# Packed query tiles and a block-diagonal key operand in two attention layers of a four-layer kernel

## The chip, the cores and the metric

The kernel runs on one core of a Trainium2 chip. The metric is the device time in microseconds (us). The core has TensorE (PE, with PEld for its weight loads), VectorE (DVE), ScalarE (ACT), GpSimd (POOL) and SyncE (SP, which issues the DMAs). They run their own instruction streams and wait for each other by semaphores.

## The reference

Four cross-attention layers are applied one after the other to `x` (16 batches of 128 tokens of 256 features), each with the same context `ctx_2048` (16 x 128 x 256). Layers 0 and 2 (and the two MLPs) stay as they are. The change touches layer 1 (16 heads of 16 features) and layer 3 (32 query heads of 8 features which share 8 key and value heads, four queries to one key). What they compute, in layer 3's notation:

```python
q = hidden_state @ Wq + bq                    # layer 1: of the layer-normed x
k = encoder_hidden_state @ Wk + bk
v = encoder_hidden_state @ Wv + bv
scores = jnp.einsum('bkgld,bksd->bkgls', q, k) * scale
scores = scores + encoder_attention_mask[:, :, None, :, :]
attn = jax.nn.softmax(scores, axis=-1)
out = jnp.einsum('bkgls,bksd->bkgld', attn, v)
out = out.transpose(0, 3, 1, 2, 4).reshape(b, l, H)
out = out @ Wo + bo
x = out + hidden_state                        # layer 3: then layer-normed, the output
```

## The kernel before

The program is a row of phases, with a barrier between them: layer 0, layer 1 (`heads_phase`, attention), its MLP, layer 2 (wide heads), its MLP, layer 3 (`heads_phase` again). `X` stays in SBUF all the time. Weights are loaded one phase ahead into `stage`; at the start of a phase ScalarE, VectorE and GpSimd split them into a rounded part and a remainder (`w[:, 0]`, `w[:, 1]`, L815, L896, L737).

`heads_phase` works on four groups of four batches (`TOK` = 512 tokens). Projections are `mm3` products (L37): three products of rounded parts and remainders, over two halves of the 256 features, so six matmuls of 512 columns for a query or key tile (L982). Before the change a tile holds four heads in slots of 32 partitions, so layer 1 has four query and four key tiles (`QT`, `KTILES`), and layer 3 eight query tiles and two key tiles. In layer 1 ScalarE empties such a tile with the bias (L799). In layer 3 a slot holds a rounded part, the remainder and a copy, so that one rounded product gives the 32-bit score: ScalarE makes `top` (L803) and `full` (L805), VectorE adds up `qk` (L852).

The scores of a pair of heads, for the four batches of the group, are eight matmuls of 128 columns into `psS` (L1028), two of them in different row groups of 32 partitions. A pair is a unit of the loop: eight score tiles of 128 x 128. Layer 1 has 8 units per group, layer 3 has 16. A unit then passes: VectorE scales and masks it into `s_sb` (L911) and takes the maximum (L915); GpSimd subtracts the maximum (L756); TensorE transposes the eight tiles into `psT` (L1052); ScalarE takes the exponential into `probs` (L840). For two units at once TensorE multiplies with the values into four column groups of `psO` (L1041; each value head has a column of ones for the sum), ScalarE copies out (L833), TensorE turns back into `psN` (L1061), VectorE divides into `att` (L877, L886).

All this is written out by hand as a software pipeline over `STEPS`. In a step s TensorE does the scores of unit s, the values (every other step), the transposes of unit s - 2, the turn back (every other step) and then the "uses" of the step; VectorE does mask and maximum of unit s, then evicts the uses of step s - 1, then divides; ScalarE evicts uses of step s - 1, copies `psO`, takes the exponential of unit s - 2. A use is a tile of other work that goes through one of two PSUM banks `psW` in turn: t (transposed input), q, k, v (projections), a (transposed attention) and o (output projection). The dictionary `when` gives the step of each use, relative to the first unit of its group; TensorE waits (`bank_free`, L958) until the use before the last one is emptied. `psS` is single: scores of unit s wait until unit s - 1 is masked (L1023). GpSimd also adds the output bias (L764) and, in layer 3, scales the output (L769, L775); VectorE does the layer norm (L500, L523; L942, L953).

## Time and profile before

| | us |
|---|---|
| median of 3 runs | 2179.26 |
| lowest, highest | 2178.9, 2185.3 |
| the profiled execution | 2174.59 |
| its span, first to last instruction | 2172.5 |
| TensorE busy over the span | 1943.9 (89%) |
| VectorE, ScalarE, GpSimd busy | 1143.7, 1196.2, 795.7 |
| mean granted TensorE clock | 0.965 of full speed |

The span holds all layers. Layer 1's attention lies between about 323 and 543 us, layer 3 between 1857 us and the end. Busy shares over the whole span say little about them, so the rows below are taken from these two stretches (and one from layer 0). A row of the timeline is a run of equal instructions: its start, its length up to the end of the last one, and in brackets how long the engine had been idle and who released it. A plain 32-bit matmul shows as two records, a rounded one (`fp32r` operands, also shown as f32) as one. L40 is the line of `mm3`, so a projection is recognised by its tiles.

### The profile page before, as it was taken

The page shows a single profiled execution, that of the slowest core. Times are in us where ns is not written, and L with a number is a line of the kernel's source. Part 1 is how long each engine was busy: PE and PEld are TensorE (multiplying, and loading weights), DVE is VectorE, ACT ScalarE, POOL GpSimd, SP SyncE. Part 2 cuts the span into 40 slices and gives each one's busy share as a digit, 9 for nine tenths or more (in the row PEclk, how much of TensorE's full clock was granted, in tenths as well). Part 3 has the DMA queues.
Part 4 walks back from the last instruction along what each step waited for, and adds up shares of the span by engine and source line. Part 5 has one row for each costly group of instructions (what it writes and reads, how often), then busy time and mean ns, then how long its engine had stood idle before and what let it go on. Part 6 is the DMA issues. An engine that isn't in the chain of part 4 may idle for free. (4 is left out here: it accounts for less than half of the span.)

```text
span 2172.5 us, 39437 instructions
## 1 busy us (share of the span) xinstructions
PE 1943.9 (89%) x15104; PEld 1634.7 (75%) x15104; DVE 1143.7 (53%) x2006; ACT 1196.2 (55%) x2511; POOL 795.7 (37%) x613
## 2 busy tenths in 40 slices
PE   6999976988794999999999999999999889788885
PEld 4666655777683888888888888888888768676774
DVE  5999975755651333333334433343433264477875
ACT  4888873433422656566656566666665442355553
POOL 1000003433214454444545445444543121345455
PEclk9999997999896999999999999999999989899998
DMA  2000002000104111212123122112121000100000
GB/s 100 24 23 24 24 18 85 22 20 1 61 0 171 49 69 54 93 68 98 49 78 117 59 88 78 69 69 78 69 78 40 1 33 0 57 17 25 21 11 20
DMA packets 34799, 111.93 MB, mean 52 GB/s; under 512 B 3520, under 2 KB 12736, under 8 KB 30016
## 3 DMA queue, kind: packets, MB, share of 16 engines
q1 hardware_dynamic: 34624, 109.52, 14.5%
q8 instruction: 119, 1.95, 0.4%
q14 instruction: 56, 0.46, 0.1%
HBM read 103.22 MB, written 6.29 MB: 50 GB/s over the span
## 5 line engine op out<-in xcount | busy, mean ns | idle before, releaser
L40 PE MATMUL l_psW<-l_hT,l_w 128*128 128x512 f32 x1056 | 295.8, 416 | 34.8 <-DVE l_attT L864 12.1
L1371 POOL TENSOR_TENSOR l_w<-stage,l_w 128x1024 fp32r<-128x1024 f32 x96 | 228.2, 2379 | 269.0 <-ACT l_w L1410 269.0
L1442 ACT ACTIVATE l_probs<-l_psS,l_peak 128x129 f32<-128x129 f32 x512 | 181.3, 367 | 178.8 <-DVE l_peak L1505 178.2
L756 POOL TENSOR_TENSOR l_s_sb<-l_s_sb,l_peak 128x1024 f32<-128x1024 f32 x96 | 183.3, 1910 | 249.1 <-DVE l_peak L915 249.1
L40 PE MATMUL l_psW<-l_cT,l_w 128*128 128x512 f32 x912 | 243.8, 403 | 2.1 <-DVE l_hT L848 2.1
L40 PEld LDWEIGHTS l_psW<-l_hT,l_w 128*128 128x128 f32 x1056 | 189.1, 192 | 72.9 <-DVE l_attT L864 13.3
L40 PE MATMUL l_psW<-l_w,l_cT 128*128 128x512 f32 (+2 forms) x960 | 234.3, 384 | 0.0
L1388 POOL TENSOR_TENSOR l_probs<-l_probs,l_rden 128x512 f32<-128x512 f32 x128 | 133.7, 1045 | 240.5 <-DVE l_rden L1508 240.2
L40 PE MATMUL l_psW<-l_w,l_attT 128*128 128x256 f32 x1728 | 212.5, 283 | 4.9 <-DVE l_attT L864 3.3
L40 PEld LDWEIGHTS l_psW<-l_w,l_attT 128*128 128x128 f32 x1728 | 210.2, 190 | 8.4 <-DVE l_attT L864 3.7
L40 PEld LDWEIGHTS l_psW<-l_cT,l_w 128*128 128x128 f32 x912 | 175.5, 193 | 45.2 <-DVE l_hT L848 3.1
L1535 DVE TENSOR_TENSOR l_v<-l_psW,l_vb 128x512 f32<-128x512 f32 x128 | 88.4, 691 | 182.5 <-PE l_psW L40 182.5
L911 DVE SCALAR_TENSOR_TENSOR l_s_sb<-l_psS,l_mask 128x1024 f32<-128x1024 f32 x96 | 117.4, 1222 | 120.3 <-PE l_psS L1028 83.6
L40 PEld LDWEIGHTS l_psW<-l_w,l_cT 128*128 128x128 f32 x960 | 158.5, 190 | 23.1
L1501 DVE SCALAR_TENSOR_TENSOR l_attT<-l_psA,l_cols,l_attT 128x512 fp32r<-128x512 f32 x128 | 96.1, 751 | 136.1 <-ACT l_attT L1429 136.1
L330 DVE TENSOR_REDUCE l_peak<-l_psS 128x4 f32<-128x1024 f32 x128 | 156.3, 1221 | 16.7 <-PE l_psS L420 16.4
L1461 ACT ACTIVATE l_probsT<-l_psT 128x512 f32<-128x512 f32 x128 | 79.0, 617 | 155.3 <-PE l_psT L1601 155.3
L1630 PEld LDWEIGHTS l_psA<-l_probsT,l_v 128*128 128x128 f32 x1024 | 126.4, 191 | 40.4 <-ACT l_probsT L1461 37.7
L840 ACT ACTIVATE l_probs<-l_psT 128x1024 f32<-128x1024 f32 x96 | 98.4, 1025 | 105.8 <-PE l_psT L1052 105.2
L1630 PE MATMUL l_psA<-l_probsT,l_v 128*128 128x128 f32 x1024 | 143.7, 283 | 12.0 <-ACT l_probsT L1461 10.3
L279 ACT ACTIVATE l_probs<-l_psT 128x1024 f32<-128x1024 f32 x128 | 131.0, 1023 | 30.6 <-PE l_psT L433 24.6
L1571 PE MATMUL l_psS<-l_k_t,l_q_t 128*128 128x129 f32 x1024 | 135.4, 274 | 0.0
(152 smaller groups left out, 3687.5 us busy)
## 6 DMA issues: line engine op xcount, KB each, us to landing
stage<-in_l_qkv SPq DMA_DIRECT2D x32, 1536.0 KB, 6.3
l_cT<-ctxT SPq DMA_DIRECT2D x16, 1024.0 KB, 5.9
l_raw_o<-in_l_o SPq DMA_DIRECT2D x32, 512.0 KB, 3.4
ctxT<-l_cT SPq DMA_DIRECT2D x16, 256.0 KB, 2.0
stage<-in_m_w SPq DMA_DIRECT2D x4, 1024.0 KB, 6.6
l_c_raw<-in_ctx SPq DMA_DIRECT2D x16, 128.0 KB, 2.4
l_vb<-in_l_vrows SPq DMA_DIRECT2D x8, 256.0 KB, 5.9
out<-l_y SPq DMA_DIRECT2D x4, 512.0 KB, 2.9
```

The lines of the kernel that those rows point to most:

```text
L40: ins = pe.matmul(out, lhs(a), rhs(b), start=first and n == 0, stop=last and n == len(terms) - 1)
L279: act.activation(probs[:, m:m + 2], psT[:, :, :].rearrange("p h (k q) -> p h k q", k=LB), ACT.Exp, scale=SCALE).then_inc(expd, 1)
L330: dve.tensor_reduce(peak[:, n % 2, 2 * half:2 * half + 2].rearrange("p h q -> p (h q)"), psS[:, :, :].rearrange("p h (q k) -> p (h q) k", ...
L756: pool.tensor_tensor(sc, sc, peak[:, s % RING].rearrange("p (n a) -> p n a", a=1) .to_broadcast([P, 2 * GROUP, P]), ALU.subtract).then_inc ...
L840: act.activation(probs[:, m:m + 2], psT[:, :, :], ACT.Exp).then_inc(expd, 1)
L911: dve.scalar_tensor_tensor(s_sb[:, s % RING], psS[:, :, :], SCALE, mask[:, G % 2].rearrange("p (a n) -> p a n", a=1) .to_broadcast([P, 2, ...
L1371: pool.tensor_tensor(w[:, p, 1, at], src, w[:, p, 0, at].bitcast(F32), ALU.subtract).then_inc(w_lo, 1)
L1388: pool.tensor_tensor(p, p, rden[:, s % 2].rearrange("p (b a) -> p b a", a=1) .to_broadcast([P, GROUP, P]), ALU.mult).then_inc(normed, 1)
L1442: ins = act.activation(probs[:, s % 2, b], psS[:, b, 0:KEYS], ACT.Exp, bias=peak[:, s % 2, b:b + 1], accum_out=den[:, s % 2, b:b + 1])
L1501: dve.scalar_tensor_tensor(attT[:, 1, c % QH], psA[:, :], col(c, C_EV), attT[:, 0, c % QH].bitcast(F32), ALU.add, ALU.subtract).then_inc(a ...
L1571: ins = pe.matmul(psS[:, b, 0:KEYS], q_t[:, s % 2, b * P:(b + 1) * P], k_t[:, s % 2, b], start=True, stop=True)
L1630: ins = pe.matmul(psA[:, b * P:(b + 1) * P], v[:, j % 2, b, i * P:(i + 1) * P], probsT[:, c % 2, b * P:(b + 1) * P], start=True, stop=True)
```

## The change

In layers 1 and 3 query and key projections are no longer padded to slots. A query tile is 128 of the 256 projected features as they are (8 heads of layer 1, 16 of layer 3), so both layers have two query tiles and two key tiles. A key tile is written `WIDE` = 32 / DH times (2 in layer 1, 4 in layer 3) into `k_t`, each time with all but one head of every 32 partitions set to zero (by scale and bias columns, `_pick` and `_picked`). A score matmul contracts 32 partitions, which hold two or four heads, against this operand, and gives the scores of these heads side by side: 256 columns in layer 1, 512 in layer 3. All of it is plain 32 bit; `top`, `full` and the add on VectorE go, and ScalarE alone empties queries and keys. In layer 3 the host repeats each key head's weights four times to match the query heads.

A unit is still eight score tiles, and there are as many as before. It now holds heads of two batches (layer 1) or of one batch (layer 3), so the values of layer 3 are four matmuls of 512 columns instead of 16 of 128. VectorE's order within a step (mask, maximum, evictions, division) is what it was.

`cT`, `v` and `att` get two buffers, the context of a group is loaded one group earlier, and `when` has a new table: the uses that were two to a step are spread over the steps, and v is projected before its group begins. In layer 3 the last layer norm begins one step later.

```diff
--- before.py
+++ after.py
...
-    H, DH, SLOT = (16, 16, 32) if first else (32, 8, 32)
+    H, DH = (16, 16) if first else (32, 8)
     KV = 16 if first else 8
-    QT, KTILES = (4, 4) if first else (8, 2)
-    NQD, PG = H // 4, H // 2
+    QT = D // P
+    WIDE = 32 // DH
+    UNIT = 8
+    EACH = UNIT // (2 * WIDE)
+    PG = H * GROUP // UNIT
+    NQD = PG // 2
     VC = KV * DH
     VB = TOK // VC if first else GROUP
+    NV_USES = GROUP // VB
     SCALE = float(DH) ** -0.5
-    NQ, NK, NV = 0, QT * P, (QT + KTILES) * P
+    NQ, NK, NV = 0, D, 2 * D
     NO = NV + VC
     NW = NO + D
-    C_MASK, C_BIAS, C_G, C_B = 0, 2, 2 + QT + KTILES, 2 + QT + KTILES + KT
+    C_PICK, C_Q = 0, WIDE
+    C_K = C_Q + QT
+    C_G = C_K + QT * WIDE
+    C_B = C_G + KT
     NC = C_B + KT
     R_V, R_O, R_G, R_B = 0, VC, VC + D, VC + 2 * D
     NR = VC + 3 * D
     RING = 3
     LAG = 2
     VALUES, TURN_OUT = 5, 6
-    PAIRS, QUADS = NG * PG, NG * NQD
+    UNITS, QUADS = NG * PG, NG * NQD
 
 
     if first:
-        when = {"q1": 0, "k1": 0, "q2": 2, "k2": 2, "q3": 4, "k3": 4, "q0": -2, "k0": -2, "t0": -7, "t1": -7,
-                "v0": 3, "v1": 3, "a0": PG + 5, "a1": PG + 5, "o0": PG + 7, "o1": PG + 7}
-        STATS, RSTD, NORM, ROUND = -10, -9, -8, -3
+        when = {"k1": 0, "q1": 1, "t0": -6, "t1": -5, "k0": -4, "v0": -3, "q0": -2, "v1": -1,
+                "a0": PG + 5, "a1": PG + 6, "o0": PG + 8, "o1": PG + 9}
+        STATS, RSTD, NORM, ROUND = -9, -8, -7, -4
     else:
-        when = {f"q{u}": 2 * u - 2 for u in range(QT - 1)}
-        when.update({"q7": 11, "t0": -4, "t1": -4, "k0": -3, "k1": 1, "v0": 3, "a0": PG + 5, "a1": PG + 5,
-                     "o0": PG + 7, "o1": PG + 7})
-        Y_STATS, Y_RSTD, Y_NORM, Y_SCALE, Y_SHIFT = PG + 9, PG + 10, PG + 11, PG + 12, PG + 13
+        when = {"k1": 2, "q1": 4, "k0": -9, "t0": -6, "t1": -5, "q0": -3, "v0": -1,
+                "a0": PG + 5, "a1": PG + 6, "o0": PG + 8, "o1": PG + 9}
+        Y_STATS, Y_RSTD, Y_NORM, Y_SCALE, Y_SHIFT = PG + 10, PG + 11, PG + 12, PG + 13, PG + 14
     BIASED = PG + 4
-    STEPS = range(-10, PAIRS + PG + 2)
+    STEPS = range(-10, UNITS + 16)
+
+    def unit(s):
+
+        G, r = divmod(s, PG)
+        if first:
+            return G, r // GROUP, r // 2 % 2 * 2, r % 2
+        return G, r // (2 * GROUP), r // 2 % GROUP, r % 2
...
-        full = None if first else t.sb("full", [P, 2, TOK])
-        top = None if first else t.sb("top", [P, 2, TOK], F32R)
-        qk = t.sb("qk", [P, QT + KTILES, TOK], F32 if first else F32R)
-        v = t.sb("v", [P, GROUP, KV, 32])
-        s_sb = t.sb("s_sb", [P, RING, 2, TOK])
-        peak = t.sb("peak", [P, RING, 2 * GROUP])
-        probs = t.sb("probs", [P, 8, TOK])
+        q_t = t.sb("q_t", [P, QT, TOK])
+        k_t = t.sb("k_t", [P, QT, GROUP, WIDE, P])
+        v = t.sb("v", [P, 2, GROUP, KV, 32])
+        s_sb = t.sb("s_sb", [P, RING, UNIT, P])
+        peak = t.sb("peak", [P, RING, UNIT])
+        probs = t.sb("probs", [P, 4, UNIT * P])
         o_sb = t.sb("o_sb", [P, 2, TOK])
-        rden = t.sb("rden", [P, NQD, GROUP, 4])
-        att = t.sb("att", [P, GROUP, D])
+        rden = t.sb("rden", [P, NQD, 16])
+        att = t.sb("att", [P, 2, GROUP, D])
...
             load_mask(0)
+            load(1)
             load_mask(1)
             if ahead:
                 for sem in (w_lo, w_lo_pool):
                     sp.wait_ge(sem, 1)
                 stage.load(sp, ahead)
             for G in range(1, NG):
-                sp.wait_ge(v_sum, G * (GROUP // VB))
-                sp.wait_ge(k_sum, G * KTILES)
-                load(G)
+                if G + 1 < NG:
+                    sp.wait_ge(v_sum, G * NV_USES)
+                    sp.wait_ge(k_sum, G * QT)
+                    load(G + 1)
                 if G >= 2:
...
-                if 0 <= s < PAIRS:
+                if 0 <= s < UNITS:
                     pool.wait_ge(peaked, s + 1)
-                    sc = s_sb[:, s % RING].rearrange("p h (b k) -> p (h b) k", b=GROUP)
-                    pool.tensor_tensor(sc, sc, peak[:, s % RING].rearrange("p (n a) -> p n a", a=1)
-                                       .to_broadcast([P, 2 * GROUP, P]), ALU.subtract).then_inc(eased, 1)
+                    pool.tensor_tensor(s_sb[:, s % RING], s_sb[:, s % RING],
+                                       peak[:, s % RING].rearrange("p (n a) -> p n a", a=1)
+                                       .to_broadcast([P, UNIT, P]), ALU.subtract).then_inc(eased, 1)
...
-                    u, j = (n, 0) if kind == "q" else (QT + n, 1)
-                    bias = cols[:, C_BIAS + u:C_BIAS + u + 1]
-                    at = ready[kind, n, G]
-                    act.wait_ge(q_sum if kind == "q" else k_sum, G * (QT if kind == "q" else KTILES) + n + 1)
-                    if first:
-                        if G > 0:
-                            act.wait_ge(scored, (G - 1) * PG + 2 * n + 2)
-                        act.activation(qk[:, u], ps[:, :], ACT.Identity, bias=bias).then_inc(stacked, 1)
+                    act.wait_ge(q_sum if kind == "q" else k_sum, G * QT + n + 1)
+                    if G > 0:
+                        act.wait_ge(scored, (G - 1) * PG + (n + 1) * (PG // QT))
+                    if kind == "q":
+                        act.activation(q_t[:, n], ps[:, :], ACT.Identity, bias=cols[:, C_Q + n:C_Q + n + 1])\
+                            .then_inc(q_set, 1)
                     else:
-                        if at > 2:
-                            act.wait_ge(stacked, at - 2)
-                        act.activation(top[:, at % 2], ps[:, :], ACT.Identity, bias=bias).then_inc(topped, 1)
-                        act.wait_ge(topped, at)
-                        act.activation(full[:, at % 2], top[:, at % 2].bitcast(F32), ACT.Identity, bias=bias,
-                                       scale=cols[:, C_MASK + j:C_MASK + j + 1]).then_inc(biased, 1)
+                        for i in range(WIDE):
+                            at = C_K + n * WIDE + i
+                            act.activation(k_t[:, n, :, i], ps[:, :].rearrange("p (b k) -> p b k", b=GROUP),
+                                           ACT.Identity, bias=cols[:, at:at + 1],
+                                           scale=cols[:, C_PICK + i:C_PICK + i + 1]).then_inc(k_set, 1)
...
-                elif kind in "qk" and not first:
-                    at = ready[kind, n, G]
-                    dve.wait_ge(biased, at)
-                    dve.tensor_tensor(qk[:, n if kind == "q" else QT + n], ps[:, :], full[:, at % 2], ALU.add)\
-                        .then_inc(stacked, 1)
                 elif kind == "v":
-                    dve.wait_ge(v_sum, G * (GROUP // VB) + n + 1)
-                    if G > 0:
-                        dve.wait_ge(pved, G * NQD)
-                    dve.tensor_tensor(v[:, n * VB:(n + 1) * VB, :, 0:DH],
+                    dve.wait_ge(v_sum, G * NV_USES + n + 1)
+                    if G >= 2:
+                        dve.wait_ge(pved, (G - 1) * NQD)
+                    dve.tensor_tensor(v[:, G % 2, n * VB:(n + 1) * VB, :, 0:DH],
...
-                    dve.scalar_tensor_tensor(s_sb[:, s % RING], psS[:, :, :], SCALE,
-                                             mask[:, G % 2].rearrange("p (a n) -> p a n", a=1)
-                                             .to_broadcast([P, 2, TOK]), ALU.mult, ALU.add).then_inc(masked, 1)
+                    dve.scalar_tensor_tensor(s_sb[:, s % RING].rearrange("p (h e) k -> p h (e k)", e=EACH), psS[:, :, :].rearrange("p i (a n) -> p (i a) n", a=WIDE), SCALE,
+                                             mask[:, G % 2, b * P:(b + EACH) * P].rearrange("p (a n) -> p a n", a=1)
+                                             .to_broadcast([P, 2 * WIDE, EACH * P]), ALU.mult, ALU.add).then_inc(masked, 1)
+                if 0 <= s < UNITS:
                     dve.wait_ge(masked, s + 1)
-                    dve.tensor_reduce(peak[:, s % RING], s_sb[:, s % RING].rearrange("p h (b k) -> p (h b) k", b=GROUP),
-                                      AX.X, ALU.max).then_inc(peaked, 1)
+                    dve.tensor_reduce(peak[:, s % RING], s_sb[:, s % RING], AX.X, ALU.max).then_inc(peaked, 1)
...
-                if kind in "qk":
-                    pe.wait_ge(stacked, ready[kind, n, G])
+                if kind == "q":
+                    pe.wait_ge(q_set, G * QT + n + 1)
+                elif kind == "k":
+                    pe.wait_ge(k_set, (G * QT + n + 1) * WIDE)
                 elif kind == "v":
-                    pe.wait_ge(v_set, G * (GROUP // VB) + n + 1)
+                    pe.wait_ge(v_set, G * NV_USES + n + 1)
...
-                if 0 <= s < PAIRS:
-                    G, r = divmod(s, PG)
-                    qt, half = divmod(r, 2)
-                    kt = qt if first else qt // 4
-                    pe.wait_ge(stacked, max(ready["q", qt, G], ready["k", kt, G]))
+                if 0 <= s < UNITS:
+                    G, tile, b, half = unit(s)
+                    pe.wait_ge(q_set, G * QT + tile + 1)
+                    pe.wait_ge(k_set, (G * QT + tile + 1) * WIDE)
                     if s >= 1:
                         pe.wait_ge(masked, s)
-                    for b in range(GROUP):
-                        at = slice(b * P, (b + 1) * P)
+                    for e in range(EACH):
+                        at = slice((b + e) * P, (b + e + 1) * P)
                         for i in range(2):
-                            slot = slice((2 * half + i) * SLOT, (2 * half + i + 1) * SLOT)
-                            ins = pe.matmul(psS[:, i, at], qk[slot, qt, at], qk[slot, QT + kt, at],
+                            slot = slice((2 * half + i) * 32, (2 * half + i + 1) * 32)
+                            out = psS[:, i].rearrange("p (a e k) -> p a e k", a=WIDE, e=EACH)
+                            ins = pe.matmul(out[:, :, e], q_t[slot, tile, at], k_t[slot, tile, b + e],
                                             start=True, stop=True)
                     ins.then_inc(scored, 1)
                 n = quad_at(s, VALUES)
                 if n is not None:
+                    G, tile, b, _ = unit(2 * n)
                     pe.wait_ge(expd, 2 * n + 2)
-                    pe.wait_ge(v_set, (n // NQD + 1) * (GROUP // VB))
+                    pe.wait_ge(v_set, (G + 1) * NV_USES)
                     if n >= 1:
                         pe.wait_ge(o_out, n)
-                    for b in range(GROUP):
-                        at = slice(b * P, (b + 1) * P)
-                        for m in range(4):
-                            head = 4 * (n % NQD) + m if first else 4 * (n % NQD // 4) + m
-                            ins = pe.matmul(psO[32 * m:32 * m + 32, at], v[:, b, head, :],
-                                            probs[:, (4 * n + m) % 8, at], start=True, stop=True)
+                    if first:
+                        for e in range(2):
+                            for j in range(2):
+                                for m in range(4):
+                                    at = slice((2 * e + j) * P, (2 * e + j + 1) * P)
+                                    ins = pe.matmul(psO[32 * m:32 * m + 32, at], v[:, G % 2, b + e, 8 * tile + 4 * j + m, :],
+                                                    probs[:, (2 * n + j) % 4, (2 * m + e) * P:(2 * m + e + 1) * P],
+                                                    start=True, stop=True)
+                    else:
+                        for i in range(4):
+                            ins = pe.matmul(psO[32 * i:32 * i + 32, :], v[:, G % 2, b, 4 * tile + i, :],
+                                            probs[:, (2 * n + i // 2) % 4, i % 2 * TOK:(i % 2 + 1) * TOK],
+                                            start=True, stop=True)
                     ins.then_inc(pved, 1)
                 u = s - LAG
-                if 0 <= u < PAIRS:
+                if 0 <= u < UNITS:
                     pe.wait_ge(eased, u + 1)
                     if u >= 1:
                         pe.wait_ge(expd, u)
-                    for i in range(2):
-                        for b in range(GROUP):
-                            at = slice(b * P, (b + 1) * P)
-                            ins = pe.transpose(psT[:, i, at], s_sb[:, u % RING, i, at], ident[:, :])
+                    for h in range(UNIT):
...
+def _pick(dh):
+
+    import numpy as np
+    return np.equal.outer(np.arange(P) % 32 // dh, np.arange(32 // dh)).astype(np.float32)
+
+
+def _picked(bias, dh):
+
+    import numpy as np
+    keep = _pick(dh) > 0
+    return np.concatenate([np.where(keep, part[:, None], np.float32(0)) for part in bias.reshape(-1, P)], axis=1)
...
-    quads = [[(4 * kt + s) * 4 + m for s in range(4)] for kt in range(2) for m in range(4)]
-    kheads = [range(4 * kt, 4 * kt + 4) for kt in range(2)]
-    w = np.concatenate([_stack_heads(g["Wq"], q, 8, 32) for q in quads]
-                       + [_stack_heads(g["Wk"], k, 8, 32) for k in kheads] + [g["Wv"], g["Wo"]], axis=1)
-    cols = [_lo_rows(32, 8, 1), _lo_rows(32, 8, 2)]
-    cols += [_stack_heads(g["bq"][None], q, 8, 32).T for q in quads]
-    cols += [_stack_heads(g["bk"][None], k, 8, 32).T for k in kheads]
-    cols += [_per_tile(g["gamma"]), _per_tile(g["beta"])]
+    at = [8 * h + d for h in range(8) for m in range(4) for d in range(8)]
+    w = np.concatenate([g["Wq"], g["Wk"][:, at], g["Wv"], g["Wo"]], axis=1)
+    cols = [_pick(8), _per_tile(g["bq"]), _picked(g["bk"][at], 8), _per_tile(g["gamma"]), _per_tile(g["beta"])]
...
```

## Rows read from the trace of the kernel before

**Rows 1.** Timeline of VectorE, masks: start, us, engine, line, operation, out<-in, idle before it.
```profile
348.04 1.22 DVE L911 SCALAR_TENSOR_TENSOR l_s_sb<-l_psS,l_mask 128x1024 f32<-128x1024 f32 x1 [6.03 <-PE l_psS L1028]
...
486.76 1.22 DVE L911 SCALAR_TENSOR_TENSOR l_s_sb<-l_psS,l_mask 128x1024 f32<-128x1024 f32 x1 [3.46 <-PE l_psS L1028]
...
525.84 1.21 DVE L911 SCALAR_TENSOR_TENSOR l_s_sb<-l_psS,l_mask 128x1024 f32<-128x1024 f32 x1
...
1875.15 1.23 DVE L911 SCALAR_TENSOR_TENSOR l_s_sb<-l_psS,l_mask 128x1024 f32<-128x1024 f32 x1 [0.83 <-PE l_psS L1028]
...
2078.77 1.22 DVE L911 SCALAR_TENSOR_TENSOR l_s_sb<-l_psS,l_mask 128x1024 f32<-128x1024 f32 x1 [0.81 <-issue]
...
2141.61 1.22 DVE L911 SCALAR_TENSOR_TENSOR l_s_sb<-l_psS,l_mask 128x1024 f32<-128x1024 f32 x1
```

**Rows 2.** Busy time in one stretch of layer 3: PE, PEld, DVE, ACT, POOL.
```profile
1990.00:2061.00 71.00, 61.35 (x670) 51.02 (x668) 56.31 (x78) 38.32 (x49) 38.52 (x21) 0.98 0.09 27
```

**Rows 3.** Timeline of TensorE in layer 1, one unit and its neighbours.
```profile
431.91 3.06 PE L40 MATMUL l_psW<-l_w,l_attT 128*128 128x256 f32 x24
...
440.80 1.56 PE L40 MATMUL l_psW<-l_cT,l_w 128*128 128x512 f32 x6
442.28 1.16 PE L1028 MATMUL l_psS<-l_qk 32*128 32x128 f32 x16
443.37 1.08 PE L1041 MATMUL l_psO<-l_probs,l_v 128*32 128x128 f32 x32
444.38 1.09 PE L1052 MATMUL l_psT<-ident,l_s_sb 128*128 128x128 f32 x8
```

**Rows 4.** Timeline of TensorE in layer 3, one unit and its query tile.
```profile
2014.17 0.66 PE L1028 MATMUL l_psS<-l_qk 32*128 32x128 f32 x8
2014.76 1.09 PE L1052 MATMUL l_psT<-ident,l_s_sb 128*128 128x128 f32 x8
2015.69 0.60 PE L1061 MATMUL l_psN<-ident,l_o_sb 128*128 128x128 f32 x4
2016.04 1.65 PE L40 MATMUL l_psW<-l_hT,l_w 128*128 128x512 f32 x6
2017.62 0.66 PE L1028 MATMUL l_psS<-l_qk 32*128 32x128 f32 x8
```

**Rows 5.** Waits of TensorE, 324 to 544 us: us in total, times, longest.
```profile
PE l_psW L40 <- DVE l_attT L864: 8.5, 3, 3.4
PE l_psW L40 <- DVE l_v L858: 7.5, 4, 2.2
...
PE l_psW L40 <- DVE X L870: 3.6, 2, 1.8
```

**Rows 6.** Waits of TensorE, 1857 to 2172 us.
```profile
PE l_psS L1028 <- DVE l_qk L852: 14.7, 11, 2.3
...
PE l_psW L980 <- DVE l_qk L852: 7.2, 3, 2.9
PE l_psW L40 <- DVE l_attT L864: 7.0, 4, 1.8
PE l_psW L40 <- DVE l_xb L870: 5.3, 3, 1.8
```

**Rows 7.** Instruction groups, 1919 to 2132 us: line, count, busy us, mean ns.
```profile
L915 DVE TENSOR_REDUCE l_peak<-l_s_sb 128x8 f32<-128x1024 f32 x48 | 58.6, 1220 | 1.6
...
L805 ACT ACTIVATE l_full<-l_top,l_cols 128x512 f32<-128x512 f32 x31 | 25.3, 817 | 1.0
...
L852 DVE TENSOR_TENSOR l_qk<-l_psW,l_full 128x512 fp32r<-128x512 f32 x30 | 20.4, 681 | 0.0
...
L953 DVE TENSOR_SCALAR l_yn<-l_xb,l_y_mean_var,l_y_root 128x256 f32<-128x256 f32 x11 | 7.4, 731 | 0.0
```

**Rows 8.** Timeline of TensorE: layer 0's values; 20 ns of layer 1's scores.
```profile
305.25 1.07 PE L447 MATMUL l_psO<-l_probs,l_v 128*32 128x256 f32 x16
...
428.96 0.38 PE L1028 MATMUL l_psS<-l_qk 32*128 32x128 f32 x2
```

70 lines of the change are left out of this document (33 added, 37 removed).

## Prediction

> **What bounds the kernel now.** Only the two `heads_phase` layers change, so I read their two stretches and nothing else. First the mask starts on VectorE: one mask per unit of eight score tiles, so the distance between masks is the pace [rows 1]. Layer 1 goes from 348.04 to 525.84 (177.8 us for 31 steps), layer 3 from 1875.15 to 2141.61 (266.5 us for 63 steps). The fourth group begins at 486.76 and at 2078.77, so the first three groups take 138.7 and 203.6 us, and what is left of the last one 39.1 and 62.8.
>
> Then the engines of a stretch one group long in layer 3 [rows 2]: of 71 us TensorE is busy 61.35, VectorE 56.31, ScalarE 38.32, GpSimd 38.52. Two engines are close to full, so I count TensorE's work, start to next start, so that pipeline tails are not counted twice. In layer 1 [rows 3] a unit's scores take 1.09 (442.28 to 443.37), the values 1.01, a query or key tile 1.48 (440.80 to 442.28), an output projection for a group 3.0 (24 matmuls; the value projection also has 24 matmuls and gets the same 3.0). In layer 3 [rows 4] scores take 0.59, eight transposes 0.93, the turn back of four outputs 0.35, a query tile 1.58 (2016.04 to 2017.62).
>
> A group of layer 1 is then 8 x 1.09 + 8 x 0.93 + 4 x 1.01 + 4 x 0.35 + 8 x 1.48 + 6.0 (v, o) + 1.9 (t and a, 16 transposes) = 41.2 us. Layer 3: 16 x 0.59 + 16 x 0.93 + 8 x 1.01 + 8 x 0.35 + 10 x 1.58 + 6.0 + 1.9 = 58.9. Three groups, without the 3.9 of an earlier group's a and o, are 119.7 and 172.8. TensorE's idle is 138.7 - 119.7 = **19.0** and 203.6 - 172.8 = **30.8 us**.
>
> The waits say where it goes. Layer 1 [rows 5]: 8.5 + 7.5 + 3.6 = 19.6 us for a PSUM bank that VectorE has still to empty (attT, v, X). Layer 3 [rows 6]: 14.7 + 7.2 for the query and key tiles that VectorE adds up (L852), 7.0 + 5.3 for banks. All are one pattern: VectorE takes mask and maximum (1.22 each [rows 1, 7]) before it empties the bank that TensorE wants in the same step.
>
> **The change part by part.**
>
> *Projections.* Layer 1 drops 4 of 8 query/key tiles per group, 4 x 1.48 = 5.9 us; layer 3 drops 6 of 10, 6 x 1.58 = 9.5 us. This is on the path, since TensorE sets the pace.
>
> *Scores.* Each unit still writes 1024 columns. Layer 1 had eight plain calls of 128 columns and gets four of 256. Each plain call shows as two records: 16 records in 1.16 us [rows 3], and a slice of 20 ns catches two of them under way [rows 8], so two row groups run abreast: eight rounds of 128. In layer 0, 16 records of 256 columns, four abreast, are four rounds of 256 and take 1.07 [rows 8]. Equal round x columns, equal time. After, layer 1 has four rounds of 256 and layer 3 two of 512, so I take 1.06 for both: layer 1 -0.03 x 8 = -0.2 per group, layer 3 +0.47 x 16 = +7.5. Bounds for layer 3: 0.59 as now, and about 2.0 if nothing runs abreast (a rival below); the row nearest in kind is layer 1's 1.09.
>
> Here a rule speaks against the change. The Trainium skill, "FP8 and Floating Point Precision", section "TensorE Precision Notes", says that a true 32-bit product makes four passes through the array; four times 0.59 would be 2.36 per unit and would put the sum beyond the time before. The layer-1 rows decide for me: the same 1024 columns, already plain, cost 1.09.
>
> *Values.* Layer 3: 16 plain calls of 128 columns become four of 512, again 1024 round-columns: 1.01 to about 1.06, +0.4 per group. Layer 1's calls stay.
>
> So TensorE's group is 41.2 - 5.9 - 0.2 = **35.1** in layer 1, and 58.9 - 9.5 + 7.5 + 0.4 = **57.3** in layer 3: layer 3 hardly gains work time, it must gain from waits.
>
> *Evictions.* In layer 3 VectorE loses ten adds of 0.68 a group [rows 7], so its 56.3 becomes 49.5, below TensorE's 57.3. ScalarE has 20 passes for ten tiles and gets 2 + 8 for four; they cost nothing while its 38 of 71 us leaves room. But a key tile now occupies ScalarE for four passes (2.8 to 3.3, by the 0.82 of L805 [rows 7]) ahead of the exponential, and the next transposes wait for that: about 1.0 per group for k1; k0 is covered by the output projection.
>
> *Schedule and double buffers.* In layer 3 the users of the two banks are now spread so that the next user of a bank that VectorE empties comes two steps later; the 34.2 us of waits [rows 6] lose their cause. What is late next is VectorE in the steps with statistics and normalisation: the four normalisations cost 4 x 0.731 = 2.9 [rows 7], the statistics about 2 (an estimate out of the rest of VectorE's 49.5), each on top of some 3.0, while TensorE has only 2.3 to 2.8 there and can be one mask ahead. I put 5.7 on each of groups 1 and 2, and 0.6 elsewhere. Three groups: 3 x (1.0 + 0.6) + 2 x 5.7 = 16 us idle, between 0 and the 30.8 of now. In layer 1 one bad pair stays: v0 is issued in step 5 and q0, which takes the same bank, in step 6. Score to mask 1.1 + mask and maximum 2.44 + eviction 0.68 is 4.2 after the step's start, TensorE is there at 1.06 + 0.93 + 0.35 = 2.3: 1.9 us. v1 to o0 costs 0.4 likewise, VectorE's layer norm some 0.7. That is 3 per group, 9 for three groups, between 0 and 19.
>
> The sum, first mask to last:
> - Layer 1, three groups: 3 x 35.1 - 3.9 + 9 = 110.4, against 138.7: **-28.3**. Rest: seven units 18.3, k1 and q1 3.0, a and o 3.9, idle 2 = 27.2 against 39.1: **-11.9** (the next group's work isn't there any more, and its own v is done earlier).
> - Layer 3, three groups: 3 x 57.3 - 3.9 + 16 = 184.0, against 203.6: **-19.6**. Rest: fifteen units 40.2, k1 and q1 3.2, a and o 3.9, idle 6 = 53.3 against 62.8: **-9.5**.
> - Ends: v0 and v1 now stand on TensorE ahead of the first scores, +1 in layer 1 and +1.5 in layer 3 (its k0 also waits for the context load; the weight split there is half as long, so -2 to +4). The output's last scaling moves a step later on GpSimd: +1.2. The second context load is queued on SP behind the first mask, so it delays nobody at the start: 0, at worst one load.
>
> Together -28.3 - 11.9 - 19.6 - 9.5 + 3.7 = **-65.6 us**. The profiled execution took 2174.6 with a span of 2172.5, 4.7 under the median; from it I get 2109, from the median of 2179.3 **2114 us**.
>
> **The rivals.**
> 1. *The idle stays.* Only work is saved, and the same 19.0 and 30.8 us come back as other waits of the same pattern, since VectorE still takes mask and maximum first. Each of the four groups gives 6.1 in layer 1 and 1.6 in layer 3, the ends +3.7: -24.4 - 6.4 + 3.7 = -27, 2152 us. For: the pattern is kept. Against: the pairs that share a bank lie further apart, and L852 is gone.
> 2. *The idle goes.* No waits but the tails: 9 + 2 + 16 + 6 = 33 us more, 2081 us. Against: VectorE's load is lumpy.
> 3. *The calls don't run abreast.* With 256 or 512 columns the second row group waits until the first is through: eight records of 256 or four of 512 in line, about 2.0 per unit by twice the 1.07 of [rows 8], +0.95 on 32 + 64 units = +91 us: **2205 us, slower**. It decides from a score time of 1.06 + 65.6/96 = 1.74 us. Against it: both rows that show abreast calls, at 128 and at 256 columns.
> 4. *It does nothing to the pace.* VectorE is what really paces both layers. In layer 1 it was busy far less than TensorE, and in layer 3 its ten adds go, so I give that little: within 0.3% of before.
>
> **How the numbers follow.** Forecast as worked out (2085 to 2135): 0.64. Rival 1: 0.20. Rival 2: 0.08. Rival 3: 0.06. Rival 4: 0.02. The bounds: idle at zero gives 2081, idle as now 2152. The range that leaves out 2 in 10 is 2085 to 2148. About 0.3% (6.5 us) is what this kernel's measurement can tell from no change. Forecast and the first two rivals are all faster than that: 0.92; the fourth is same: 0.02; the third slower: 0.06.
>
> **What would show it.** Scores in layer 3 at about 1.05 us a unit with four records, and 1.05 with eight in layer 1, show the abreast step right; about 2 shows rival 3. Mask to mask from the first to the last should take about 138 in layer 1 and 237 in layer 3. No wait of scores for a query or key tile should be left in the waits, one wait of a projection for v about 1.9 long per group in layer 1, and in layer 3 the longest steps should be those where VectorE normalises. If TensorE's idle in three groups is near 19 and 31 again, rival 1 is right. I am most likely wrong in the idle, which is judged step by step and not read from a row.

## The result, and the profile after

The changed kernel takes 2109.82 us (median of 4 runs, 2107.25 to 2117.09) against 2179.08 for the kernel before, timed beside it (median of 4 runs): a ratio of 0.9689, interval 0.965 to 0.9728. Forecast were 2114, between 2085 and 2148. The profiled execution took 2110.29 with a span of 2108.2, against 2174.59 and 2172.5 before.

The masks on VectorE after the change, in the columns of [rows 1] (the mask is now L918). The first three lines are layer 1 (first mask, first of the fourth group, last), the others layer 3:

```profile
346.82 1.23 DVE L918 SCALAR_TENSOR_TENSOR l_s_sb<-l_psS,l_mask 128x1024 f32<-128x1024 f32 x1 [1.75 <-PE l_psS L1037]
...
456.32 1.23 DVE L918 SCALAR_TENSOR_TENSOR l_s_sb<-l_psS,l_mask 128x1024 f32<-128x1024 f32 x1 [1.46 <-issue]
...
484.25 1.22 DVE L918 SCALAR_TENSOR_TENSOR l_s_sb<-l_psS,l_mask 128x1024 f32<-128x1024 f32 x1
...
1838.72 1.23 DVE L918 SCALAR_TENSOR_TENSOR l_s_sb<-l_psS,l_mask 128x1024 f32<-128x1024 f32 x1 [10.14 <-PE l_psS L1037]
...
2022.20 1.22 DVE L918 SCALAR_TENSOR_TENSOR l_s_sb<-l_psS,l_mask 128x1024 f32<-128x1024 f32 x1 [2.93 <-PE l_psS L1037]
...
2076.12 1.22 DVE L918 SCALAR_TENSOR_TENSOR l_s_sb<-l_psS,l_mask 128x1024 f32<-128x1024 f32 x1
```

These starts cut the execution into stretches, in us; "start" is from a phase's first instruction to its first mask:

| | before | after | difference | forecast |
|---|---|---|---|---|
| layer 1, start | 25.0 | 23.6 | -1.4 | +1 |
| layer 1, first mask to last | 177.8 | 137.4 | -40.4 | -40.2 |
| last mask to the MLP | 17.9 | 19.4 | +1.5 | 0 |
| MLP, layer 2, MLP (untouched) | 1313.4 | 1308.6 | -4.8 | 0 |
| layer 3, start | 18.0 | 26.5 | +8.5 | +1.5 |
| layer 3, first mask to last | 266.5 | 237.4 | -29.1 | -29.1 |
| last mask to the end | 30.8 | 32.0 | +1.2 | +1.2 |

The two long stretches came out as long as forecast; the ends did not. The untouched layers' -4.8 is chance: over the twelve profiled executions of this study that stretch lies between 1307.8 and 1315.2, whatever the kernel.

TensorE's waits after, in the columns of [rows 5] and [rows 6], the larger ones; the first three lines are layer 1 (320 to 502 us), the others layer 3 (1820 to 2110 us), where those for the context (`ctxT`) and for `l_k_t` fall into the start:

```profile
PE l_psS L1037 <- DVE l_s_sb L918: 5.3, 6, 1.7
PE l_psW L40 <- DVE l_v L863: 3.0, 5, 0.8
PE l_psW L40 <- DVE l_attT L869: 1.7, 1, 1.7
...
PE l_psS L1037 <- DVE l_s_sb L918: 11.3, 11, 2.0
PE l_psW L40 <- DMA l_cT<-ctxT: 9.1, 1, 9.1
PE l_psT L1067 <- POOL l_s_sb L768: 3.2, 2, 1.6
PE l_psW L989 <- ACT l_k_t L814: 2.1, 1, 2.1
PE l_psW L40 <- DVE l_attT L869: 1.7, 1, 1.7
```

The 19.6 us of bank waits of layer 1 are 4.7 now, and of the 34.2 of layer 3 only 1.7 for attT are left (beside 1.5 for hT, not shown). What is left is the wait of scores for the mask. One group of layer 3, in the columns of [rows 2]:

```profile
1961.00:2022.00 61.00, 58.11 (x378) 34.85 (x376) 49.81 (x67) 29.74 (x38) 38.53 (x22) 1.00 0.05 14
```

TensorE is busy 58.1 of 61 us, where it was 61.35 of 71; VectorE has 49.8 (49.5 was forecast). Units on TensorE, which answer [rows 3, 4] (layer 1 first, then layer 3):

```profile
436.79 1.13 PE L1037 MATMUL l_psS<-l_k_t,l_q_t 32*128 32x256 f32 x8
437.85 1.08 PE L1052 MATMUL l_psO<-l_probs,l_v 128*32 128x128 f32 x32
...
1969.85 1.13 PE L1037 MATMUL l_psS<-l_k_t,l_q_t 32*128 32x512 f32 x4
1970.91 1.06 PE L1057 MATMUL l_psO<-l_probs,l_v 128*32 128x512 f32 x8
1971.91 1.09 PE L1067 MATMUL l_psT<-ident,l_s_sb 128*128 128x128 f32 x8
```

From start to next start, scores take 1.06 in both layers (436.79 to 437.85, 1969.85 to 1970.91), and layer 3's values 1.00. The scores have eight and four records, four calls of 256 and two of 512 columns, as the forecast said they would show.

### The profile page after: what moved, and what is told of

The parts are those of the page before. It is cut to its first block and busy times, and to the rows that moved or that the text cites. A ratio compares the mean times of both kernels' runs of the same rounds, so it can differ in the third digit from the quotient of the medians.

```text
span 2108.2 us, 36265 instructions
## 1 busy us (share of the span) xinstructions
PE 1912.9 (91%) x13584; PEld 1544.5 (73%) x13584; DVE 1121.8 (53%) x1966; ACT 1154.7 (55%) x2463; POOL 795.2 (38%) x613
## 5 line engine op out<-in xcount | busy, mean ns | idle before, releaser
L1457 ACT ACTIVATE l_probs<-l_psS,l_peak 128x129 f32<-128x129 f32 x512 | 181.3, 367 | 178.8 <-DVE l_peak L1520 178.2
L40 PE MATMUL l_psW<-l_hT,l_w 128*128 128x512 f32 x864 | 239.8, 413 | 6.1 <-DVE l_v L863 2.0
L40 PE MATMUL l_psW<-l_w,l_cT 128*128 128x512 f32 (+2 forms) x960 | 238.9, 389 | 0.0
L40 PE MATMUL l_psW<-l_cT,l_w 128*128 128x512 f32 x864 | 230.6, 403 | 9.1 <-DMA l_cT<-ctxT 9.1
L40 PEld LDWEIGHTS l_psW<-l_cT,l_w 128*128 128x128 f32 x864 | 164.2, 192 | 48.6 <-issue 9.6
L40 PEld LDWEIGHTS l_psW<-l_w,l_cT 128*128 128x128 f32 x960 | 162.8, 195 | 23.9
L40 PEld LDWEIGHTS l_psW<-l_hT,l_w 128*128 128x128 f32 x864 | 153.3, 191 | 35.1 <-DVE l_hT L555 4.2
L918 DVE SCALAR_TENSOR_TENSOR l_s_sb<-l_psS,l_mask 128x1024 f32<-128x1024 f32 x96 | 117.3, 1222 | 76.2 <-PE l_psS L1037 63.6
L1645 PEld LDWEIGHTS l_psA<-l_probsT,l_v 128*128 128x128 f32 x1024 | 126.4, 191 | 40.4 <-ACT l_probsT L1476 37.8
L1645 PE MATMUL l_psA<-l_probsT,l_v 128*128 128x128 f32 x1024 | 143.7, 283 | 12.0 <-ACT l_probsT L1476 10.3
L1067 PEld LDWEIGHTS l_psT<-ident,l_s_sb 128*128 128x128 f32 x768 | 86.2, 145 | 68.0 <-issue 53.5
```

The lines of the kernel that those rows point to most:

```text
L40: ins = pe.matmul(out, lhs(a), rhs(b), start=first and n == 0, stop=last and n == len(terms) - 1)
L918: dve.scalar_tensor_tensor(s_sb[:, s % RING].rearrange("p (h e) k -> p h (e k)", e=EACH), psS[:, :, :].rearrange("p i (a n) -> p (i a) n", ...
L1067: ins = pe.transpose(psT[:, h // 4, h % 4 * P:(h % 4 + 1) * P], s_sb[:, u % RING, h], ident[:, :])
L1457: ins = act.activation(probs[:, s % 2, b], psS[:, b, 0:KEYS], ACT.Exp, bias=peak[:, s % 2, b:b + 1], accum_out=den[:, s % 2, b:b + 1])
L1645: ins = pe.matmul(psA[:, b * P:(b + 1) * P], v[:, j % 2, b, i * P:(i + 1) * P], probsT[:, c % 2, b * P:(b + 1) * P], start=True, stop=True)
```

## The experiments

All but one (evictions ahead of the maximum, in the kernel before) edit the changed kernel. Ratios are against the kernel before, timed beside each of them. The changed kernel's stretches, for comparison: layer 1 137.4, layer 3 237.4, start of layer 3 26.5.

**Packing without the new schedule.** The two tables of uses are clumped as they were before, or nearly so: in layer 3 the q and k of a tile now share a step, which they did not before, and in layer 1 t0 and t1 keep a step each. Packing and double buffers stay.

```diff
-        when = {"k1": 0, "q1": 1, "t0": -6, "t1": -5, "k0": -4, "v0": -3, "q0": -2, "v1": -1,
-                "a0": PG + 5, "a1": PG + 6, "o0": PG + 8, "o1": PG + 9}
+        when = {"q1": 0, "k1": 0, "q0": -2, "k0": -2, "t0": -6, "t1": -5,
+                "v0": 3, "v1": 3, "a0": PG + 5, "a1": PG + 5, "o0": PG + 7, "o1": PG + 7}
...
-        when = {"k1": 2, "q1": 4, "k0": -9, "t0": -6, "t1": -5, "q0": -3, "v0": -1,
-                "a0": PG + 5, "a1": PG + 6, "o0": PG + 8, "o1": PG + 9}
+        when = {"q1": 0, "k1": 0, "q0": -2, "k0": -2, "t0": -4, "t1": -4,
+                "v0": 3, "a0": PG + 5, "a1": PG + 5, "o0": PG + 7, "o1": PG + 7}
```

> The changed kernel with packed tiles and double buffers, but with the uses clumped in the steps that they had before (two to a step, v in step 3 of its own group). Theory (packing removes work, the spread schedule removes waits, both count): from the first mask to the last, layer 1 grows from 137.4 to 143 to 152 us and layer 3 from 237.4 to 242 to 260; the start of layer 3 gets shorter, since v and the early k0 no longer stand ahead of the first scores. Rival A (packing is the whole gain, the schedule nothing): both stretches stay within 3 us. Rival B (the schedule is the gain): layer 1 back above 165, layer 3 above 258.

Measured: 2149.84 us, ratio 0.9874 (0.9858 to 0.9891). In the profiled execution, the slowest of the four with 2154.11, layer 1 takes 166.6 and layer 3 254.1. Packing with double buffers gives 11.2 of layer 1's 40.4 and 12.4 of layer 3's 29.1; the table gives 29.2 and 16.7. In layer 1 that is more than I expected of the table: 166.6 is beyond the 165 that was to be the sign of rival B. Part of the reason is in TensorE's busy time and clock from the first mask to the last, in the columns of [rows 2] (the clock is the third number from the end). Two lines are of this kernel, layer 1 and layer 3, and two of the changed kernel:

```profile
349.12:515.72 166.60, 145.52 (x1263) 115.37 (x1263) 114.93 (x144) 63.27 (x82) 69.13 (x38) 0.89 0.05 15
1864.26:2118.39 254.13, 241.01 (x1392) 144.64 (x1396) 190.19 (x242) 110.11 (x138) 138.49 (x76) 0.90 0.05 15
...
346.82:484.25 137.43, 128.41 (x1232) 101.41 (x1231) 116.80 (x142) 62.60 (x81) 68.82 (x38) 0.96 0.05 18
1838.72:2076.12 237.40, 224.49 (x1369) 130.81 (x1372) 189.02 (x243) 108.87 (x137) 138.31 (x76) 0.95 0.05 16
```

The granted clock is at half for 37.5 and 51.8 us of this kernel's two stretches, for 10.2 and 25.1 us of the changed kernel's and for 13.7 and 13.5 us of those before. A unit's scores take nearly twice as long there (a row of 2.08 instead of 1.13), so I estimate the price of the half clock as half of TensorE's busy time under it. What is left of the busy time is the work at full clock:

| us, first mask to last | work at full clock | price of half clock (estimate) | TensorE idle |
|---|---|---|---|
| layer 1, before | 150.9 | 6.8 | 20.1 |
| layer 1, clumped table | 127.7 | 17.8 | 21.1 |
| layer 1, changed | 123.6 | 4.8 | 9.0 |
| layer 3, before | 223.7 | 6.7 | 36.1 |
| layer 3, clumped table | 215.1 | 25.9 | 13.1 |
| layer 3, changed | 213.3 | 11.2 | 12.9 |

So packing takes away 23.2 and 8.6 us of work, and in layer 3 also 23.0 us of idle time, but with the clumped table the half clock costs 11.0 and 19.2 us more than before. Of the 45.9 us that the table gives, 27.7 are a lower price of the half clock, 12.3 are idle time (nearly all of it in layer 1), and 5.9 are work that now lies outside of the stretches (as I read it, the first group's v, which stands ahead of the first mask). The lower clock is not chance: over the whole execution it is 0.948 to 0.954 in the four runs with the clumped table and 0.958 to 0.963 in the eight of the changed kernel. Why the clumped table brings it no run here separates. From the kernel before to the changed one the clock nearly cancels: the two stretches' 69.5 us are 37.7 of work and 34.3 of idle time saved, with 2.5 more for the half clock.

Where idle time arises in layer 1 is shown by the timelines of TensorE and VectorE in this kernel; the number in brackets is the idle time before:

```profile
428.10 1.23 DVE L918 SCALAR_TENSOR_TENSOR l_s_sb<-l_psS,l_mask 128x1024 f32<-128x1024 f32 x1 [3.51 <-PE l_psS L1037]
...
441.34 1.23 DVE L918 SCALAR_TENSOR_TENSOR l_s_sb<-l_psS,l_mask 128x1024 f32<-128x1024 f32 x1 [3.02 <-PE l_psS L1037]
...
443.74 2.96 DVE L523 TENSOR_SCALAR l_ln_xn<-X,l_ln_mean_var,l_ln_rstd 128x256 f32<-128x256 f32 x4
...
447.98 1.13 PE L1037 MATMUL l_psS<-l_k_t,l_q_t 32*128 32x256 f32 x8 [0.90 <-DVE l_s_sb L918]
```

After a step with two uses VectorE has stood idle for 3.0 to 3.5 us, waiting for TensorE; in the next step, which has four transposes as its only use while VectorE normalises, TensorE waits for the mask. The scores are one mask ahead at most, so I take it that a step costs about what its slower engine needs, and a group the sum of these maxima, not the larger of two sums. That is an argument from these rows; the runs show that layer 1's idle time stays at 21 us under the clumped table and falls to 9 under the spread one.

**Scores twice.** The same score matmul is written two times, in layer 3 and, in another run, in layer 1; the result of the second is the same.

```diff
-                    for e in range(EACH):
+                    for e in [e for e in range(EACH) for _ in range(1 if first else 2)]:
```

> The changed kernel, with layer 3's score matmuls issued twice into the same place (the second overwrites the first with the same numbers): eight records instead of four in each of 64 units. Theory (TensorE sets the pace, the score takes about 1.05 us a unit): +55 to +67 us, nearly all of it between the first and the last mask of layer 3. Rival (VectorE sets the pace, TensorE has slack): +25 us or less.

> The changed kernel with layer 1's score matmuls issued twice into the same place, 16 records instead of 8 in each of 32 units: 0.86 us more of TensorE per unit. Theory (TensorE sets the pace in layer 1 in most steps, VectorE in some): 16 to 27 us more between the first and the last mask of layer 1. Rival (VectorE sets it): 10 us more or less.

Measured: layer 3 goes from 237.4 to 280.4, +43.0 (fewer than the 55 expected, far more than the rival's 25), in one profiled execution of 2151.11 us. What was added is in TensorE's timeline of this run:

```profile
1961.14 1.99 PE L1037 MATMUL l_psS<-l_k_t,l_q_t 32*128 32x512 f32 x8 [0.37 <-DVE l_s_sb L918]
1963.06 1.09 PE L1067 MATMUL l_psT<-ident,l_s_sb 128*128 128x128 f32 x8
```

From start to next start 1.92 instead of 1.06: 0.86 a unit, 13.8 a group, 54 over the 63 steps. The first group is longer by 14.2 (57.8 to 72.0), the next two, 72.1 each, by about 11 over the 60.9 and 61.4 of the changed kernel's second execution (last experiment). Layer 1 goes from 137.4 to 156.9 (2131.91 us in all), +19.5 of 27 us added (31 x 0.87). Three quarters of the added work show. Divided as above, layer 3 has 53.6 us of work more, 7.4 less of idle time and 3.2 less for the half clock; layer 1 has 26.2, 1.9 and 4.8. At an equal clock 46.2 and 24.3 us of the added work would show, so TensorE paces most steps of both layers. The rest goes into idle time that it had.

**Half a maximum.** The maximum is taken over half of the keys, so the values subtracted are not the whole row's maximum; VectorE has 0.53 us less to do per unit (1.22 to 0.69), some 53 us in both layers.

```diff
-                    dve.tensor_reduce(peak[:, s % RING], s_sb[:, s % RING], AX.X, ALU.max).then_inc(peaked, 1)
+                    dve.tensor_reduce(peak[:, s % RING], s_sb[:, s % RING, :, 0:P // 2], AX.X, ALU.max).then_inc(peaked, 1)
```

> The changed kernel, but VectorE takes the maximum over 64 of the 128 keys of each score tile (any shift gives the same softmax as long as nothing overflows), so VectorE loses about 0.55 us in each of 96 units, 53 us in all. Theory (TensorE sets the pace, VectorE only in the steps where it normalises): 3 to 15 us faster. Rival (VectorE sets the pace): 35 us faster or more.

Measured: 2093.5 us, ratio 0.9612 (0.9589 to 0.9635). Layer 1 -8.3, layer 3 -5.1 of 53 us taken away. Of a microsecond added on TensorE about 0.77 shows (62.5 of 81), of one taken off VectorE about 0.25 (13.4 of 53). Here too the clock has a part: from layer 1's first mask to its last it is at full (1.00) in this run, as in the one with layer 1's scores twice, where it was 0.96 in the changed kernel. Divided as above, 7.4 of the 13.4 us are a lower price of the half clock (4.8 in layer 1, 2.6 in layer 3) and 4.9 less idle time of TensorE. An addition and a removal need not be priced alike, but both say the same: TensorE sets the pace of most steps, and VectorE's own part is small.

**A shorter start of layer 3.** k0 goes after t0 and t1, v0 after the first scores.

```diff
-        when = {"k1": 2, "q1": 4, "k0": -9, "t0": -6, "t1": -5, "q0": -3, "v0": -1,
+        when = {"v0": 1, "k1": 2, "q1": 4, "t0": -6, "t1": -5, "k0": -4, "q0": -3,
```

> The changed kernel with layer 3's k0 moved from step -9 to step -4 and v0 from step -1 to step 1. Theory (the 26.5 us from the start of layer 3 to its first mask are the wait of k0 for the context load, of t1 for k0's bank and v0 ahead of the scores): the start shrinks by 7 to 10 us; in the groups k0 now fills a step in which VectorE normalises, 1 to 3 us more off; v0 comes back as 2.8 us in the first group: 6 to 11 us faster in all. Rival (the start is bound by the weight split or the load whatever the order): within 2 us.

What it was meant to mend is in the timeline of the changed kernel, TensorE and ScalarE at layer 3's start (the phase begins at 1812.22):

```profile
1820.27 2.90 PE L40 MATMUL l_psW<-l_cT,l_w 128*128 128x512 f32 x6 [9.06 <-DMA l_cT<-ctxT]
1823.27 2.78 ACT L814 ACTIVATE l_k_t<-l_psW,l_cols 128x512 f32<-128x512 f32 x4 [9.34 <-PE l_psW L40]
1826.10 1.12 PE L989 MATMUL l_psW<-ident,X 128*128 128x128 f32 x4 [2.08 <-ACT l_k_t L814]
...
1831.42 5.16 PE L40 MATMUL l_psW<-l_w,l_cT 128*128 128x64 f32 x24
1836.51 2.08 PE L1037 MATMUL l_psS<-l_k_t,l_q_t 32*128 32x512 f32 x4
```

k0 waits first of all for the context load, the second transposes behind it wait for k0's bank and its four passes on ScalarE, and v0 stands ahead of the first scores; all of it at half the clock, so v0 takes 5.16 and the scores 2.08, a row that has 1.13 at full clock. Measured: the start falls from 26.5 to 16.2, TensorE's wait for the context from 9.1 to 2.6. Of the 10.3 us layer 3's stretch gives back 2.6 (v0 now lies inside it, and the last group has a stretch at half clock). In the profiled execution 6.0 more are lost in parts that this edit leaves alone, before layer 3 begins; I take that for chance. The median is 2107.05, ratio 0.9676 (0.9659 to 0.9693), against 0.9689 for the change: the cause of the start is shown, the gain of the whole isn't.

**Evictions ahead of the maximum**, in the kernel before and in the changed one. The lines of the kernel before:

```diff
                                              .to_broadcast([P, 2, TOK]), ALU.mult, ALU.add).then_inc(masked, 1)
+                for args in uses_at(s - 1):
+                    use(*args)
+                if 0 <= s < PAIRS:
                     dve.wait_ge(masked, s + 1)
...
                                       AX.X, ALU.max).then_inc(peaked, 1)
-                for args in uses_at(s - 1):
-                    use(*args)
```

> The kernel before, with VectorE's order in a step turned: mask, evictions, maximum instead of mask, maximum, evictions. Nothing else. My reading of the waits before was that TensorE stands because VectorE empties a bank only after mask and maximum. Theory: each of the 9 such waits in layer 1 and of the 24 in layer 3 shrinks by up to the 1.2 us of a maximum: 10 to 35 us faster, on the first-to-last mask of both layers. Rival (the maximum is then late by as much, and the subtraction, the transposes and the mask behind it with it): within 6 us, or slower.

> The changed kernel with the same turn of VectorE's order: mask, evictions, maximum. Theory (hardly a wait for a bank is left, 3.0 us in layer 1 and 1.7 in layer 3, and the maximum comes later): between 4 us faster and 8 us slower. Rival (the order still sets the pace): 10 us faster or more.

Measured in the kernel before: 2146.96 us, ratio 0.9894 (0.9854 to 0.9935); layer 1 -11.6, layer 3 -17.2. TensorE's waits in it, layer 1 and then layer 3, answer [rows 5, 6]:

```profile
PE l_psW L40 <- DVE l_attT L864: 6.0, 3, 2.2
PE l_psW L40 <- DVE l_v L858: 2.5, 4, 1.0
PE l_psW L40 <- DVE X L870: 1.0, 2, 0.5
...
PE l_psW L981 <- DVE l_qk L852: 4.9, 2, 2.5
PE l_psW L40 <- DVE l_attT L864: 3.2, 4, 1.7
PE l_psS L1029 <- DVE l_qk L852: 2.7, 2, 2.4
PE l_psW L40 <- DVE l_xb L870: 1.5, 3, 0.5
```

19.6 became 9.5 and 34.2 became 12.3: the waits of before did stand behind the maximum, as I read them. In the changed kernel the same turn gives -3.1 in layer 1 and nothing in layer 3 (2107.04 us, ratio 0.9698, 0.9668 to 0.9728, beside 0.9689): the new table had already taken their cause away.

**The normalisation on ScalarE.** With the shorter start, the four normalisations of layer 3's output go from VectorE to ScalarE (the shift is made on GpSimd).

```diff
+                G = None if first else group_at(s, Y_NORM)
+                if G is not None:
+                    act.wait_ge(y_off_set, G + 1)
...
+                    for b in range(GROUP):
+                        act.activation(yn[:, b], xb[:, b], ACT.Identity, bias=y_off[:, b:b + 1],
+                                       scale=y_root[:, b:b + 1]).then_inc(y_normed, 1)
...
-                        for b in range(GROUP):
-                            dve.tensor_scalar(yn[:, b], xb[:, b], y_mean_var[:, b, 0:1], y_root[:, b:b + 1],
-                                              ALU.subtract, ALU.mult).then_inc(y_normed, 1)
```

> The kernel with the short start of layer 3 (k0 at step -4, v0 at step 1), and in addition the normalisation of the last layer norm moved from VectorE to ScalarE (four passes per group, with two small operations more on GpSimd). VectorE loses 4 x 0.4 to 0.7 us per group in the step where scores wait for a mask for up to 2.0 us. Theory (the uneven load of VectorE is what is left as idle in layer 3): 4 to 10 us faster than the short start alone, from first to last mask of layer 3 in groups 1 to 3. Rival (TensorE's work alone sets the pace by now): within 2 us.

Measured: 2102.52 us, ratio 0.9676 (0.9646 to 0.9705), where the shorter start alone has the same ratio. Layer 3's stretch is 237.6 against 240.0, and the two groups in which I had put the cost don't gain: 61.2 and 61.2, with the normalisation on VectorE 61.2 and 60.7. That says less about the normalisation than I meant it to. With the shorter start k0 fills the step in which VectorE normalises, and the wait behind the normalisation, 0.94 a group in the changed kernel, is gone in both kernels; what stays in both is a wait of 1.2 behind the statistics. Expected were 4 to 10 us; the rival, at most 2, is nearer.

**Again, and both small mends together.** The changed kernel once more, and beside it the shorter start with evictions first in layer 1 alone.

```diff
+                if first:
+                    for args in uses_at(s - 1):
+                        use(*args)
...
-                for args in uses_at(s - 1):
-                    use(*args)
+                if not first:
+                    for args in uses_at(s - 1):
+                        use(*args)
```

> The changed kernel as it is, beside the next one on the same chip, and a second profile of it. Every theory: ratio to the kernel before 0.965 to 0.973. The layers that the change leaves alone should show by how much one execution differs from another: the stretch between layer 1 and layer 3 took 1313.4 us in the profile of before and 1308.6 in that of the changed kernel. Theory (those 4.8 us are chance): it comes out anywhere between 1308 and 1314. Rival (the change makes the untouched layers faster): 1308 to 1309 again.

> The changed kernel with layer 3's short start (k0 at step -4, v0 at step 1) and, in layer 1 alone, VectorE's order mask, evictions, maximum. Theory (the two gains of single runs, 7 us from layer 3's start to its last mask and 3 us in layer 1, add up): 5 to 11 us faster than the changed kernel of the same call. Rival (what is saved there is lost again to a lower granted clock or to chance): within 3 us.

Measured: the changed kernel 2109.32, ratio 0.9726 (0.9689 to 0.9763); with both mends 2101.99 (2098.0 to 2105.27), ratio 0.9679 (0.9644 to 0.9714). Apart from half a maximum, which leaves work out, that is the lowest median here, beside the 2102.52 of the normalisation on ScalarE. The intervals overlap, so the 7.3 us between the medians are likely, not shown. Second stretches of the changed kernel: layer 1 137.4, layer 3 235.4, start of layer 3 24.2.

## Why the prediction was right, and where it was not

**Score and value times: right.** 1.06 in both layers, as taken, 1.00 for layer 3's values (about 1.06 was taken). Rival 3, the calls in line at 2.0, is out. The rule of the Trainium skill, "FP8 and Floating Point Precision", section "TensorE Precision Notes", that a true 32-bit product makes four passes, would have made 2.36 of 0.59. A plain unit shows two records per call and 1.8 times the time of a rounded one; no run here separates the passes inside a record.

**VectorE's load: right.** 49.8 in a group of 61, 49.5 forecast.

**The stretches: right in size, partly for another reason.** Layer 1: three groups 109.5 (110.4 forecast), rest 27.9 (27.2). Layer 3: three groups 183.5 (184.0), rest 53.9 (53.3). Three terms inside were wrong:
- v0 to q0 in layer 1 was to cost 1.9 a group. The row for v is 3.0 over five waits, none longer than 0.8.
- k1's four passes on ScalarE were to cost 1.0 a group. The transposes that wait for the exponential behind it lose 0.9 in layer 3's stretch altogether, in four waits of at most 0.2.
- Statistics and normalisation on VectorE were to cost 5.7 on the second and third groups each. They cost 2.6, of 2.9 us of idle time, as three waits of scores for the mask in just these steps. In the third group they are (the first line is the statistics, the fourth the normalisation, the others are scores):

```profile
2001.19 1.39 DVE L949 BATCH_NORM_STATS2 l_y_stat<-l_xb 128x6 f32<-128x256 f32 x4
...
2004.24 1.13 PE L1037 MATMUL l_psS<-l_k_t,l_q_t 32*128 32x512 f32 x4 [1.23 <-DVE l_s_sb L918]
...
2007.22 1.13 PE L1037 MATMUL l_psS<-l_k_t,l_q_t 32*128 32x512 f32 x4 [0.39 <-DVE l_s_sb L918]
...
2009.33 2.09 DVE L960 TENSOR_SCALAR l_yn<-l_xb,l_y_mean_var,l_y_root 128x256 f32<-128x256 f32 x4
...
2012.70 1.13 PE L1037 MATMUL l_psS<-l_k_t,l_q_t 32*128 32x512 f32 x4 [0.94 <-DVE l_s_sb L918]
```

The groups take 64.8 and 60.9, in the second execution 60.9 and 61.4; the 64.8 includes 10.2 us at half clock (1894.6 to 1904.8).

So the waits stand where I put them, at about half the size, and layer 3's size was right partly by luck. For its three groups 168 us of work (3 x 57.3 - 3.9) and 16 idle were forecast; divided as above, the 183.5 are 164.4 of work, 9.7 idle and 9.4 for the half clock, a term that the forecast didn't have. In the second execution the half clock costs 4.3 and the three groups take 178.8. In layer 1 the 109.5 are 96.5 of work (3 x 35.1 - 3.9 = 101.4 forecast), 8.2 idle (9 forecast) and 4.8 for the half clock. The forecast's parts of a group of layer 1 also add up to 41.3 us and not to 41.2, which is 0.4 over three groups.

**Work and waits: the work as taken, the half clock left out.** I took 4 x 6.1 = 24.4 us in layer 1 and 6.4 in layer 3 as saved by the packing whatever the table. The work that the packing takes away is that, 23.2 and 8.6, but with the clumped table the stretches are only 11.2 and 12.4 shorter. Rival 1 was to be the packing with its waits unmended; the kernel with the clumped table is the nearest to that, and that 2152 stands close to its 2149.84 is luck. The idle time stays in layer 1 (20.1 to 21.1), as this rival had it, but not in layer 3 (36.1 to 13.1), and the half clock, which no rival had, costs 30.2 us more.

**The ends: the step that failed.** +3.7 was forecast; layer 3's start alone is +8.5 (+6.2 in the second execution), beyond my bound of +4. I wrote that k0 waits for the context load and gave that and v0 together 1.5; I had not followed that k0 is now first in TensorE's order, so t0, t1 and q0 stand behind the load, and t1 also behind k0's bank and its four passes, nor that so much of it runs at half clock (a mean of 0.57 over this start, from 1812.2 to 1838.7, and of 0.71 over that of before, from 1857 to 1875.1). The short start shows it: with k0 behind t0 and t1 the wait is 2.6. Layer 1's start was -1.4 (+1 forecast), its end +1.5 (0). The ends together are -1.4 + 1.5 + 8.5 + 1.2 = +9.8 against +3.7. By luck the untouched layers took 4.8 us less, which hides most of the difference in the profiled executions (2110.29 against 2109 forecast from that execution).

## What to carry to other kernels

In a pipeline whose engines can be only a step ahead of each other, try adding up the larger engine of every step, not the engines' totals (argued here, not shown). When two kernels are compared, divide a stretch into work, idle time and the price of a lower clock before naming a cause: here the spread table gave more than the packing, but most of that was time at half clock, not waiting. When an order is turned, walk through the first iteration by itself: what has become first in line may wait for a load that was hidden, with everything behind it. Plain 32-bit score matmuls in two row groups took the same time for 1024 columns whether a call had 128, 256 or 512.
